# A graph layer's node stage reads x a second time, already turned, and TensorE turns only the row means

## What was changed

The host hands over a second copy of x, `xt`, laid out by group with the features on the partitions, and w already turned. SP loads `xt` group by group into `x_turned`. TensorE turns the means of a group's rows, spread over 128 columns, one block per tile. DVE subtracts them from `x_turned` for the whole group at once, into a PSUM tensor of three banks (`ps_c`); ACT makes the high half with a relu out of it, DVE the low half. The product is thus of relu(x - mean). The neighbour part is multiplied by std before it is added, and 1/std is the scale of the final relu. The chain has one more reciprocal and a product with `has_edges` in place of the shift; two of its values lie in PSUM. The products rotate through three PSUM buffers, not six. The weights' 32 blocks are no longer turned on TensorE.

```diff
+        h_hi = sb("h_hi", [P, 2, FC, GW], F32R)
+        h_lo = sb("h_lo", [P, 2, FC, GW], F32R)
         n_bn = sb("n_bn", [P, 3, U, 6])
         n_mv = sb("n_mv", [P, 3, U, 2])
         n_small = sb("n_small", [P, 3, 6, U])
-        hn = sb("hn", [P, 3, F])
         gathered = xe
         node_idx = sb("node_idx", [P, 3, U], I32)
         y = a_out
...
-        ps_w = [ps_t[0], ps_t[1], ps_y[0], ps_y[1]]
+        ps_c = ctx.enter_context(nc.psum_tensor("ps_c", [P, FC, GW], F32))
+        ps_m = pb("ps_m")
+        ps_y = [ps_h[0], ps_h[1], ps_a[0]]
+        n_root, n_std = ps_a[1][:, 0:U], ps_a[1][:, U:2 * U]
         w_order = list(range(FC, KW)) + list(range(FC))
...
                 sp.dma_start(xn[:, s, :, :], x_grid[:, bass.ds(t0, U), :]).then_inc(n_loaded[s], 16)
 
+            def load_turned(it, g):
+
+                if not g_inside(it, g):
+                    return
+                it, g = later((it, g), XR, 0)
+                u, rows = g_shape(it, g)
+                sp.dma_start(x_turned[:, g % 3, :, 0:u * rows],
+                             xt[bass.ds(it * XR + g, 1), :, :, 0:u * rows].rearrange("a p c n -> p (a c) n")).then_inc(xt_loaded[g % 3], 16)
+
             def store_edges(it, k):
 
...
                 load_group(b, ks)
+                if g_inside(it, s + 3):
+
+                    sp.wait_ge(n_centered, it * XR + s + 1)
+                    load_turned(it, s + 3)
 
...
                 nc.scalar.activation(n_small[0:rows, g % 3, 0, 0:u], n_mv[0:rows, g % 3, 0:u, 1], ACT.Sqrt,
                                      bias=eps[0:rows, 0:1]).then_inc(n_sd, 1)
 
-            def n_norm(it, k):
-
-                if not n_inside(it, k):
-                    return
-                it, k = later((it, k), NB, 0)
-                rows, g = n_rows(it, k), k // U
-
-                act.wait_ge(n_chain, (it * XR + g + 1) * CHAIN)
-                nc.scalar.activation(hn[0:rows, k % 3, :], xn[0:rows, g, k % U, :], ACT.Relu,
-                                     bias=n_small[0:rows, g % 3, 5, k % U:k % U + 1],
-                                     scale=n_small[0:rows, g % 3, 4, k % U:k % U + 1]).then_inc(n_h, 1)
-
-            def n_high(it, k):
-                if not n_inside(it, k):
-                    return
-                early = is_first(it) and k < 3
-                it, k = later((it, k), NB, 0)
-                rows = n_rows(it, k)
-
-                act.wait_ge(n_turned, it * NB + k + 1)
-
-                if early:
-                    act.wait_ge(e_product, TE - 3 + k + 1)
-                else:
-                    act.wait_ge(n_product, it * NB + (k - 3 + 1))
-                nc.scalar.activation(h_hi[:, n_place(k), :, 0:rows],
-                                     ps_t[k % 2][:, :].rearrange("p (c n) -> p c n", c=FC)[:, :, 0:rows],
-                                     ACT.Copy).then_inc(n_hi, 1)
+            def n_high(it, g):
+
+                if not g_inside(it, g):
+                    return
+                early = is_first(it) and g < 2
+                it, g = later((it, g), XR, 0)
+                u, rows = g_shape(it, g)
+
+                act.wait_ge(n_centered, it * XR + g + 1)
+                if not early:
+
+                    act.wait_ge(n_product, it * NB + (g - 1) * U)
+                nc.scalar.activation(h_hi[:, g % 2, :, 0:u * rows], ps_c[:, :, 0:u * rows], ACT.Relu).then_inc(n_hi, 1)
...
+                                     scale=n_small[0:rows, (k // U) % 3, 4, k % U:k % U + 1]).then_inc(n_relu, 1)
 
             def node_step(it, k):
 
-                norm_first = is_first(it) and k < U
-                n_high(it, k + 1)
-                if norm_first:
-                    n_norm(it, k + 2)
                 if not (is_first(it) and k == 0):
                     n_relu_step(it, k - 1)
-                if not norm_first:
-                    n_norm(it, k + 2)
+                if k % U == 0:
+                    n_high(it, k // U + 1)
                 if k % U == U - 1:
                     n_sqrt(it, k // U + 2)
...
+            def n_root_step(it, g):
+
+                if not g_inside(it, g):
+                    return
+                it, g = later((it, g), XR, 0)
+                u, rows = g_shape(it, g)
+
+                dve.wait_ge(n_sd, it * XR + g + 1)
+                nc.vector.reciprocal(n_root[0:rows, 0:u], n_small[0:rows, g % 3, 0, 0:u]).then_inc(n_chain, 1)
+
             def n_chain_step(it, g):
-                if isinstance(it, int) and it * NB + g * U >= NT:
+
+                if not g_inside(it, g):
                     return
                 it, g = later((it, g), XR, 0)
-                rows = n_rows(it, g * U)
-                u = U if rows == P else 1
-
-                dve.wait_ge(n_sd, (it * XR + g) + 1)
-                for n in range(CHAIN):
-                    chain_op(n, n_small[0:rows, g % 3, :, 0:u], n_mv[0:rows, g % 3, 0:u, :], n_chain,
-                             (it * XR + g) * CHAIN)
+                u, rows = g_shape(it, g)
+                vr, q, c, r = (n_small[0:rows, g % 3, m, 0:u] for m in range(1, 5))
+                var, root, std = n_mv[0:rows, g % 3, 0:u, 1], n_root[0:rows, 0:u], n_std[0:rows, 0:u]
+                base = (it * XR + g) * CHAIN
+
+                dve.wait_ge(n_chain, base + 1)
+                nc.vector.scalar_tensor_tensor(out=vr, in0=var, scalar=EPS, in1=root, op0=ALU.add,
+                                               op1=ALU.mult).then_inc(n_chain, 1)
+                dve.wait_ge(n_chain, base + 2)
+                nc.vector.tensor_tensor(q, vr, root, ALU.mult).then_inc(n_chain, 1)
+                dve.wait_ge(n_chain, base + 3)
+                nc.vector.tensor_scalar(c, q, -0.5, 1.5, ALU.mult, ALU.add).then_inc(n_chain, 1)
+                dve.wait_ge(n_chain, base + 4)
+                nc.vector.tensor_tensor(r, c, root, ALU.mult).then_inc(n_chain, 1)
+                dve.wait_ge(n_chain, base + 5)
+                nc.vector.reciprocal(std, r).then_inc(n_chain, 1)
+
+            def n_scale_step(it, g):
+
+                if not g_inside(it, g):
+                    return
+                it, g = later((it, g), XR, 0)
+                u, rows = g_shape(it, g)
+
+                dve.wait_ge(n_chain, (it * XR + g + 1) * CHAIN)
+                nc.vector.tensor_tensor(n_small[0:rows, g % 3, 5, 0:u], has_edges[0:rows, bass.ds((it * XR + g) * U, u)],
+                                        n_std[0:rows, 0:u], ALU.mult).then_inc(n_scale, 1)
+
+            def n_center(it, g):
+
+                if not g_inside(it, g):
+                    return
+                it, g = later((it, g), XR, 0)
+                u, rows = g_shape(it, g)
+
+                dve.wait_ge(n_means, it * XR + g + 1)
+                dve.wait_ge(xt_loaded[g % 3], (it * 2 + g // 3) * 16 + 16)
+                means = ps_m[:, 0:u * rows].unsqueeze(1).to_broadcast([P, FC, u * rows])
+                nc.vector.tensor_tensor(ps_c[:, :, 0:u * rows], x_turned[:, g % 3, :, 0:u * rows], means,
+                                        ALU.subtract).then_inc(n_centered, 1)
+
+            def n_low(it, g):
+
+                if not g_inside(it, g):
+                    return
+                it, g = later((it, g), XR, 0)
+                u, rows = g_shape(it, g)
+
+                dve.wait_ge(n_hi, it * XR + g + 1)
+                nc.vector.scalar_tensor_tensor(out=h_lo[:, g % 2, :, 0:u * rows], in0=ps_c[:, :, 0:u * rows], scalar=0.0,
...
-                if k % U == U - 2:
-
-                    ahead = k + 2 + 2 * U
-                    if isinstance(it, int):
-                        ahead = min(ahead, NT - it * NB)
-                    dve.wait_ge(n_stats, it * NB + ahead)
                 rows = n_rows(it, k)
 
                 dve.wait_ge(n_product, it * NB + k + 1)
+                dve.wait_ge(n_scale, it * XR + k // U + 1)
                 dve.wait_ge(n_gathered[k % 6], (it * 3 + k // 6) * 16 + 16)
 
                 if early:
                 else:
                     dve.wait_ge(n_added, it * NB + (k - 3 + 1))
                 nc.vector.scalar_tensor_tensor(out=y[0:rows, n_place(k), :], in0=gathered[0:rows, k % 6, :],
-                                               scalar=has_edges[0:rows, bass.ds(it * NB + k, 1)],
-                                               in1=ps_y[k % 6][0:rows, :], op0=ALU.mult, op1=ALU.add).then_inc(n_y, 1)
+                                               scalar=n_small[0:rows, (k // U) % 3, 5, k % U:k % U + 1],
+                                               in1=ps_y[k % 3][0:rows, :], op0=ALU.mult, op1=ALU.add).then_inc(n_y, 1)
 
             dve.wait_ge(mask_set, 2)
 
             def node_step(it, k):
 
-                low_first = is_first(it) and k < U
-                if low_first:
-                    n_low(it, k + 1)
                 if not (is_first(it) and k == 0):
                     n_edge_part(it, k - 1)
+                if k % U == 0:
+                    n_center(it, k // U + 1)
```

(174 more changed lines are left out.)

6 lines of the change are left out of this document (removed).

## The computation

```python
h = jnp.maximum(_layernorm(x, axis=-1), 0.0)      # (x - mean) / sqrt(var + 1e-5)
msgs = h[src]
summed = jax.ops.segment_sum(msgs, dst, num_segments=N)
deg = jax.ops.segment_sum(ones, dst, num_segments=N)
neighbor_mean = summed / jnp.maximum(deg, 1.0)[:, None]
message = jnp.concatenate([h, neighbor_mean], axis=-1)
out = x + relu(jnp.einsum('of,nf->no', w, message))
```

## Where the time went without the edit

| | |
|---|---|
| time, median of three runs | 1671.54 us (1670.07 to 1674.7) |
| span of the profiled execution | 1668.8 us |
| PE busy | 1623.1 us, 97% |
| PEld (weight loads, overlap PE) | 1292.1 us, 77% |
| DVE busy | 1370.9 us, 82% |
| ACT busy | 957.0 us, 57% |
| POOL busy | 1156.7 us, 69% |
| granted TensorE clock | 0.8 in the first of 40 slices, 0.9 or more (shown as 9) in all others |
| HBM read, written | 239.31 MB, 128.39 MB |

### One profiled run, no edit

How to read it: one execution, slowest core, us unless ns; L and a number is a source line. 1 busy time by engine, 2 the same in 40 slices (tenths; PEclk the granted TensorE clock), 3 DMA queues, 4 the chain that set the end, 5 groups by cost and what they waited for, 6 DMA issues and landing times.

```text
span 1668.8 us, 31409 instructions
## 1 busy us (share of the span) xinstructions
PE 1623.1 (97%) x7865; PEld 1292.1 (77%) x7865; DVE 1370.9 (82%) x3457; ACT 957.0 (57%) x1657; POOL 1156.7 (69%) x1221
## 2 busy tenths in 40 slices
PE   4999999999999999999999999999999999999997
PEld 3888888877777777777777777777777777777776
DVE  5999999978888878878877888777888887788785
ACT  2666666655555555555555555555555555555554
POOL 6677777537767777776777776777776777776775
PEclk8999999999999999999999999999999999999999
DMA  5677766835455554455555445455455555445442
GB/s 138 182 183 195 182 182 181 247 107 188 170 180 174 171 182 170 169 179 176 171 180 173 168 173 182 169 181 175 169 172 182 170 176 180 169 170 183 170 154 92
DMA packets 98031, 288.56 MB, mean 173 GB/s; under 512 B 32240, under 2 KB 32660, under 8 KB 98008
## 3 DMA queue, kind: packets, MB, share of 16 engines
q1 hardware_dynamic: 55576, 239.19, 40.7%
q0 software_dynamic: 42432, 49.12, 12.8%
HBM read 239.31 MB, written 128.39 MB: 220 GB/s over the span
## 4 chain that ended last, share of the span: by engine, by line
PE 40%; issue 19%; DVE 19%; ACT 10%; POOL 7%; DMA 1%; POOLq 1%; DVEq 1%; ACTq 0%; SPq 0%
PE ps_t L1142 9%; DVE n_small L818 7%; ACT hn L593 6%; DVE a_out L1058 4%; PE ps_a L1124 4%; PE ps_a L1125 4%; PE ps_a L1127 4%; PE ps_h L1127 4%; PE ps_h L1125 4%; PE ps_h L1124 4%; POOL slot_of_node L458 4%; ACT op_hi L610 4%; PE ps_y L1124 2%; POOL xe L454 2%; PE ps_y L1125 2%
## 5 line engine op out<-in xcount | busy, mean ns | idle before, releaser
L538 POOL TENSOR_TENSOR xn<-xn,a_out 128x512 f32<-128x512 f32 x391 | 502.9, 1286 | 310.4 <-ACT a_out L700 296.0
L610 ACT ACTIVATE op_hi<-ps_t 128x512 fp32r<-128x512 f32 x391 | 233.6, 597 | 438.9 <-PE ps_t L1142 437.4
L527 POOL DMA_INDIRECT xe<-edge_rows,node_idx x391 | 397.2, 1016 | 68.3 <-issue 39.0
L1124 PE MATMUL ps_a<-w_hi,op_hi 128*128 128x512 f32 x912 | 380.0, 417 | 2.1 <-DVE op_lo L942 2.1
L1125 PE MATMUL ps_a<-w_lo,op_hi 128*128 128x512 f32 x912 | 361.2, 396 | 0.0
L1027 DVE TENSOR_TENSOR op_lo<-ps_t,op_hi 128x512 fp32r<-128x512 f32 x391 | 268.9, 688 | 59.1 <-ACT op_hi L610 55.8
L593 ACT ACTIVATE hn<-xn,n_small 128x512 f32<-128x512 f32 x391 | 314.8, 805 | 1.3 <-DVE n_small L827 1.3
L700 ACT ACTIVATE a_out<-a_out 128x512 f32<-128x512 f32 x391 | 245.3, 627 | 116.1 <-DVE a_out L1058 115.5
L839 DVE BATCH_NORM_STATS2 n_bn<-xn 128x6 f32<-128x512 f32 x391 | 267.1, 684 | 0.0
L1142 PEld LDWEIGHTS ps_t<-ident,hn 128*128 128x128 f32 x1564 | 185.3, 141 | 105.3 <-ACT hn L593 56.1
L1142 PE MATMUL ps_t<-ident,hn 128*128 128x128 f32 x1564 | 241.6, 277 | 14.3 <-ACT hn L593 5.8
(11 more groups left out here) (102 smaller groups left out, 2087.1 us busy)
## 6 DMA issues: line engine op xcount, KB each, us to landing
xn<-x SPq DMA_DIRECT2D x130, 768.0 KB, 4.3
out<-xn SPq DMA_DIRECT2D x130, 768.0 KB, 3.3
edge_rows<-a_out SPq DMA_DIRECT2D x98, 256.0 KB, 3.7
xe<-edge_rows,node_idx POOLq DMA_INDIRECT x391, 3.9
d_all<-sorted_dst SPq DMA_DIRECT2D x16, 384.0 KB, 4.3
w_rows<-w SPq DMA_DIRECT2D x2, 1024.0 KB, 11.2
xe<-x,edge_idx POOLq DMA_INDIRECT x98, 4.8
slot_of_node<-edge_idx POOLq DMA_INDIRECT x98, 4.2
```

The costliest lines, as they stand in the source:

```text
L527: pool.indirect_dma_start(gathered[0:rows, r, :], None, a_dram, bass.IndirectOffsetOnAxis(node_idx[0:rows, (k // U) % 3, k % U:k % U + 1], 0),
L538: nc.gpsimd.tensor_tensor(place, place, y[0:rows, n_place(k), :], ALU.add).then_inc(n_added, 1)
L610: nc.scalar.activation(h_hi[:, n_place(k), :, 0:rows], ps_t[k % 2][:, :].rearrange("p (c n) -> p c n", c=FC)[:, :, 0:rows], ACT.Copy).then ...
L1124: nc.tensor.matmul(ps[0:rows, :], hi[:, c, 0:rows], w_hi[:, w0 + c, :], start=(c == 0), stop=False)
```

## Timing with the edit

Change in run time: +0.33%.

The changed kernel takes 1675.76 us (median of 7 runs, 1675.2 to 1677.84) against 1670.48 us of the kernel before in the same runs: a ratio of 1.0033, 95% interval 1.0022 to 1.0044. I had forecast 1555 us and a range of 1525 to 1605.

What follows compares the result with a forecast made beforehand. TensorE was taken to bound the node stage. With TensorE at 8.94 and DVE at 8.66 us, both close to 8.8, plus 0.3 of waits, 9.1 us per group saves 117 us over 130.3 groups: 1555 us, range 1525 to 1605.

Steps and rivals of the forecast that it cites:

- a product and three blocks would cost 8.94 us per group: TensorE, node stage: three products of 2.89 us plus 0.27 us for three turning blocks, 8.94 us per group.
- two passes over 1536 columns would cost 1.74 us each: DVE, node stage: centring and low half at about 1.74 us each replace three 688 ns subtractions, +1.42 us per group.
- the 0.97 us that one of its steps lost beside POOL's addition: DVE's small-operation chain: a 3-column step held back while POOL works on SBUF; the new chain guessed spared, -0.97 us.
- 1.96 + 0.2 - 0.97 = 1.19: DVE's small-operation chain: one more small operation adds about 0.2 us, and the spared hold takes off 0.97 us.
- about 0.3 us of waits: Node stage: few product buffers, one `ps_c` and DVE waiting for ACT's high half add some 0.3 us per group.
- 8.66 us of work: DVE per group in the node stage: 8.01 + 1.42 + 0.2 - 0.97 = 8.66 us.
- 768 KB more per group would not matter: Transfers in the node stage: the DMA share of 0.51 leaves some room for another 768 KB per group.
- the edge stage would stay as it is, save a microsecond or two: Edge stage, ahead of the node stage: unchanged, save a microsecond or two for the weights.
- The way in which I said it could end slower: Node stage: centring, ACT's pass and low half queue through `ps_c`, 10.3 us per group, about 1711 us; slower had chance 0.06.

## Looking back

### Why the prediction was wrong

The main cause, stated outright: the change took 1.0 us per group of three tiles off TensorE, which bounded the node stage, but put 1.2 us on DVE, which with its waits became the bound at 10.0 us per group. That this is the very pace TensorE had had is a coincidence, and makes the two times nearly equal. In the stretch from 700 to 1600 us DVE was busy 825.7 us (720.8 before) and TensorE 802.4 (891.6 before), and all 97.6 us of TensorE's idle time were spent waiting for statistics from DVE. Two edits to DVE alone show it: with one 3-column intermediate moved from SBUF to PSUM the changed kernel took 1588.0 us, and with two DVE instructions swapped in order 1625.3 us, against 1675.8.

- **That TensorE bounds the kernel before, and that a product and three blocks would cost 8.94 us per group: right.** TensorE was busy 8.92 us per group after.
- **That two passes over 1536 columns would cost 1.74 us each: right.** They took 1.756 and 1.758.
- **That the chain of small operations that makes std and 1/std would be spared the 0.97 us that one of its steps lost beside POOL's addition: wrong, and this is the largest term that failed.** I looked at the two-operand steps alone. A one-operand step, with source and result both in SBUF, stood in the same place and took 854 ns in place of about 160, ending within 0.04 us of POOL's addition in 128 of 131 groups. In all the chain's steps took 1.82 us per group (sum of their means), where the forecast's terms leave them 1.96 + 0.2 - 0.97 = 1.19. With its source in PSUM the held step took 161 ns and the kernel 1588.0 us, ratio 0.9502 (0.9486 to 0.9517): 88 us for 0.69 us in each of 130 groups. That time lies inside my range, so this one term was enough to miss it. The Trainium skill, page "SBUF — State Buffer", section "Who interferes with whom", says that a DVE instruction with two SBUF inputs contends with a GpSimd one that reads SBUF, that tensor_scalar can contend as well, in its two-port mode, and that the later of the two to issue is blocked; page "VectorE: DVE Perf Modes", section "Why PSUM operands drop a tier", says that a PSUM operand rules that mode out. By these, both the step of before (two SBUF inputs) and that of after (SBUF to SBUF) had to wait for an addition that had begun ahead of them, and the one with its source in PSUM not; the traces agree, with 1.14, 0.86 and 0.16 us.
- **That about 0.3 us of waits come on top: too small.** The forecast of 9.1 us per group leaves DVE, at 8.66 us of work, 0.44 us idle. DVE's idle time was 900 - 825.7 = 74.3 us, 0.83 us per group. 0.31 of it was the wait for ACT's pass over the group, which I had named but counted in the 0.3 with all else; the rest was short gaps between the dependent steps of the chain and about 1 us at each turn of the loop, every six groups. With the statistics put in front of that wait the kernel took 1625.3 us, ratio 0.9729 (0.9712 to 0.9745): 0.38 us came back in each group, the wait and an overlap of about 0.1 us between instructions.
- **DVE's sum, in one line:** forecast 8.66 us busy and 9.1 us per group, measured 9.17 and 10.0. With both edits one execution took 1537.8 us, below the 1555 forecast; three others took 1613 to 1616.5 us. That a kernel without the two losses gets below the forecast is thus seen in one execution only.
- **That 768 KB more per group would not matter: right for this kernel.** With a quarter of them left the kernel took 1673.6 us against 1675.8. It does not hold for a faster one: in the profiled execution with both edits, at 1616.5 us, 54% of the chain that ended last were stores of the output, each landing 8.3 us after issue, and the centring waited 54.4 us of 900 for the second copy.
- **That the edge stage would stay as it is, save a microsecond or two: wrong, and this is all of the measured 0.33%.** The first node output came at 369.0 us, not 361.2, in two executions that differ by 7.2 us (the medians by 5.3), while the node stage behind it was equally long in both, 1307.6 and 1307.0 us. The first loads of the second copy fell between the last stores of edge rows, which ACT waited for (5.4 us in sum from 300 to 370 us), and ACT's first pass over a group, 1.43 us, stood ahead of scalings that the last edge product waits for. With those loads moved to the first edge tiles, and the first centring and the first high half moved behind the work that they had held up, the kernel took 1670.2 us, ratio 1.0002 (0.9993 to 1.0011). Moving the centring alone gave nothing (1677.5 us), since ACT's pass then waited for it. Part of the delay is the last edge product itself, at a granted clock of 0.50 (356.4 to 358.5 us): its first eight matmuls took 3.16 us, where those of an edge product ahead of it took 1.96. The other parts were not told apart further.
- **The way in which I said it could end slower**, centring, ACT's pass and the low half in line through the single PSUM tensor at 1.4 us more per group, happened only to a small part: 0.31 us of such waiting, as other DVE work filled the rest. The kernel did end slower, by the passage and not in this way.

### What to carry to other kernels

When work is moved off the engine that bounds a stage, add up the serial cycle of the engine that receives it, instruction by instruction as well as wait by wait: an engine busy 9.17 us of 10 bounded the stage here as fully as one busy 9.91 had done. If an operation of three columns takes a microsecond where its neighbours take 0.16, look which other engine's instruction ends with it, and then go through every step of the new order for the same pattern, not only the step that had it. A prefetch for the next stage and its first instructions want a look at what they delay in the last tiles of the stage before. If a kernel that got faster shows two times, compare how far each store is issued behind the loads.

### What the runs showed of the hardware that was not expected

- An fp32 tensor_scalar on 128 x 3 values, SBUF to SBUF, took 854 ns in the mean beside an addition of POOL that reads SBUF, and 161 ns from PSUM. In the edge-to-node passage of the changed kernel, where POOL was idle, the same instruction took 0.17 us.
- In the last edge product of the changed kernel the matmuls followed each other at 0.43 us and not at 0.23. The granted clock from 356.4 to 358.5 us was 0.50, which is the lower level, 1.2 GHz; it had been 1.00 from 353.0 to 355.3, where TensorE stood idle for 2.19 us, and was 1.00 again from 360 to 364. In the run with the mended passage a wait of 2.05 us was not followed by it (1.00 from 353.8 to 358.0). Two rows of the changed kernel:

```profile
355.95 0.63 PE L1145 MATMUL ps_a<-w_hi,op_hi 128*128 128x512 f32 x1
356.38 0.63 PE L1146 MATMUL ps_a<-w_lo,op_hi 128*128 128x512 f32 x1
```

- The same transfers had two prices: with the 3-column intermediate in PSUM the DMA share was 0.75 at 273 GB/s (1000 to 1200 us) and a store, issued 3.8 to 6.9 us behind the loads, landed after 3.3 us; in the profiled execution with both edits it was 0.81 at 266 GB/s (900 to 1100 us) and a store, issued 0.5 to 0.6 us behind them, landed after 8.3 us.
- Two DVE instructions with no wait between them overlap in the trace: a pass over 128 x 512 values took 0.69 us and the next one started 0.60 us after it; for 128 x 1536 values the figures are 1.76 and 1.66 to 1.68 us. Added up, the durations of DVE's instructions thus come to more than the time that they fill.
